# State-space block with a mixture of experts: the inter-chunk decay factors loaded by DMA, the causal mask folded into the size product, two PSUM banks in turn

## The diff under test

- The exponentials of the sizes, `exp(A_cum)`, are computed once for all chunks in the prologue (`e_first`, 128 x 256), stored to DRAM, and loaded by DMA, broadcast over the 128 partitions, into the first half of `LE`, half a sequence (up to 1 MB) at a time. The loads for the next sequence are issued after the `state` steps of chunks 3 and 7. GpSimd waits for these loads and no longer for the exponential.
- The product that made the broadcast sizes is gone. The `exp` step writes one bank of 512 columns, the banks of even and odd chunks take turns, and the exponential reads 512 columns.
- Rows 15 to 127 of `csl` and `csr`, zero before, are filled with rows of the triangle and the mask by GpSimd copies, so that the size product adds most of the mask; the separate mask product covers only the first 14 columns of each head.
- The order of `STEPS` is another one.

```diff
+    NSIZE = 3 + 3 * H
-        first3 = sb("first3", [P, P], bf16)
+        e_first = le_flat[:, 15 * TN:16 * TN]
+        e_rows = nc.dram_tensor("e_rows", (1, NT * H * P), f32, kind="Internal").ap()
...
         STEPS = [
             ('job', 0),
             ('chunk', 0), ('conv', 0),
-            ('chunk', 1), ('conv', 1), ('state', 0), ('square', 1), ('exp', 4), ('conv', 2), ('sum', 1),
-            ('chunk', 2), ('outproj', 1), ('ms', 1), ('chain', 1), ('exp', 5), ('job', 1), ('conv', 3), ('exp', 6),
-            ('newton', 1), ('state', 1), ('conv', 4), ('exp', 7), ('apply', 1), ('conv', 5),
-            ('chunk', 3), ('state', 2), ('silu', 0), ('job', 4), ('back', 0), ('state', 3), ('gate', 0), ('job', 2),
-            ('chunk', 4), ('exp', 8), ('x1', 1), ('conv', 6), ('outproj', 0), ('square', 0), ('conv', 7),
-            ('chunk', 5), ('silu', 1), ('sum', 0), ('conv', 8), ('exp', 9), ('state', 4), ('ms', 0), ('chain', 0),
-            ('job', 3),
-            ('chunk', 6), ('conv', 9), ('exp', 10), ('conv', 10), ('logits', 0), ('conv', 11), ('newton', 0),
-            ('state', 5), ('silu', 2),
-            ('chunk', 7), ('apply', 0), ('job', 5), ('x1', 0), ('state', 6), ('silu', 3), ('back', 1), ('exp', 11),
-            ('state', 7), ('logits', 1), ('gate', 1),
+            ('chunk', 1), ('square', 1), ('conv', 1), ('state', 0), ('exp', 4), ('sum', 1), ('conv', 2),
+            ('chunk', 2), ('outproj', 1), ('exp', 5), ('ms', 1), ('job', 1), ('chain', 1), ('conv', 3), ('state', 1),
+            ('exp', 6), ('newton', 1), ('exp', 7), ('conv', 4), ('apply', 1), ('conv', 5), ('exp', 8),
+            ('chunk', 3), ('state', 2), ('silu', 0), ('job', 4), ('state', 3), ('gate', 0), ('job', 2),
+            ('chunk', 4), ('back', 0), ('x1', 1), ('conv', 6), ('square', 0),
+            ('chunk', 5), ('sum', 0), ('exp', 9), ('conv', 7), ('state', 4), ('outproj', 0), ('silu', 1), ('conv', 8),
+            ('ms', 0), ('chain', 0), ('job', 3),
+            ('chunk', 6), ('exp', 10), ('conv', 9), ('conv', 10), ('newton', 0), ('exp', 11), ('logits', 0),
+            ('conv', 11), ('apply', 0), ('state', 5),
+            ('chunk', 7), ('silu', 3), ('job', 5), ('state', 6), ('back', 1), ('x1', 0), ('silu', 2), ('state', 7),
+            ('gate', 1), ('logits', 1),
         ]
...
-            sp.wait_ge(S["consts_cast"], 1)
+            sp.wait_ge(S["consts_cast"], 4)
...
+            sp.wait_ge(S["pre_exp"], 6)
+            sp.dma_start(e_rows[0, :].rearrange("(a r l) -> r a l", a=2, l=P),
+                         e_first.rearrange("p (a l) -> p a l", a=2)).then_inc(S["e_out"], 16)
             sp.wait_ge(S["rows_out"], 48)
+            sp.wait_ge(S["e_out"], 16)
...
+            def load_e(s, half):
+                HT = TPS // 2
+                lo = 1 - half
+                at = (s * TPS + half * HT + lo) * (H * P)
+                src = e_rows[:, at:at + (HT - lo) * H * P].rearrange("o (t n) -> o t n", n=H * P)
+                sp.dma_start(LE[:, half * HT + lo:(half + 1) * HT, 0, :], src.to_broadcast([P, HT - lo, H * P])
+                             ).then_inc(e_in[half], 16)
+
             load_rows(0, 0)
             load_rows(0, 1)
+            sp.wait_ge(S["p0_tr"], NM)
+            sp.wait_ge(S["consts_cast"], 7)
+            sp.wait_ge(S["fixed_in"], 16 * (TPS + 1))
+            load_e(0, 0)
+            load_e(0, 1)
...
+                    elif what == "state" and proj and k % (TPS // 2) == TPS // 2 - 1:
+                        half = k // (TPS // 2)
+                        sp.wait_ge(S["c_done"], s * TPS + k + 1)
+                        sp.wait_ge(e_in[half], (s + 1) * 16)
+                        load_e(s + 1, half)
...
+                if k == 4:
+                    act.wait_ge(S["pre_dve"], 14)
+                    nc.scalar.activation(e_first, tail_bank[:, 0:TN], ACT.Exp).then_inc(S["pre_exp"], 1)
...
-                        nc.scalar.activation(LE[:, k % TPS, :, :], exp_bank[:, :, :], ACT.Exp).then_inc(S["exp_done"], 1)
+                        nc.scalar.activation(LE[:, k % TPS, 1, :], exp_bank[:, k % 2, :], ACT.Exp).then_inc(S["exp_done"], 1)
...
-            nc.gpsimd.memset(csl[:, :, :], 0.0).then_inc(S["zeroed"], 1)
-            nc.gpsimd.memset(csr[:, :, :], 0.0).then_inc(S["zeroed"], 1)
-            nc.gpsimd.memset(first3[:, :], 0.0).then_inc(S["zeroed"], 1)
-            pool.wait_ge(S["zeroed"], 7)
+            pool.wait_ge(S["zeroed"], 4)
...
+                nc.gpsimd.tensor_copy(maskb[:, :], mask_f).then_inc(S["consts_cast"], 1)
+                nc.gpsimd.tensor_copy(csr[:, :, :].rearrange("p t (h l) -> p (t h) l", h=H),
+                                      mask_f.unsqueeze(1).to_broadcast([P, TPS * H, P])).then_inc(S["consts_cast"], 1)
+                nc.gpsimd.tensor_copy(csl[:, :, :], tri.unsqueeze(1).to_broadcast([P, TPS, P])).then_inc(S["consts_cast"], 1)
...
-                            pool.wait_ge(S["exp_done"], T + 1)
+                            half = k // (TPS // 2)
+                            if k == 1 or k == TPS // 2:
+                                pool.wait_ge(e_in[half], (s + 1) * 16)
...
-                        wait(pe, "exp_done", T)
-                        mm(exp_bank[:, 0, :], first3[:, :], csr[:, j, :], start=True, stop=True)
-                        mm(exp_bank[:, 1, :], csl[:, j, :], csr[:, j, :], start=True, stop=False)
-                        mm(exp_bank[:, 1, :].rearrange("p (h l) -> p h l", h=H), identb[:, :],
-                           maskb[:, :].unsqueeze(1).to_broadcast([P, H, P]),
+                        wait(pe, "exp_done", T - 1)
+                        mm(exp_bank[:, k % 2, :], csl[:, j, :], csr[:, j, :], start=True, stop=False)
+                        mm(exp_bank[:, k % 2, :].rearrange("p (h l) -> p h l", h=H)[:, :, 0:NSIZE - 1], identb[:, :],
+                           maskb[:, 0:NSIZE - 1].unsqueeze(1).to_broadcast([P, H, NSIZE - 1]),
                            start=False, stop=True).then_inc(S["de_done"], 1)
```

More of the change, by code:

```diff
@@ L185, in second_in @@
             return [sx_bank, ys_bank][(g + 1) % 2] if g else proj_bank[1]
+        e_rows = nc.dram_tensor("e_rows", (1, NT * H * P), f32, kind="Internal").ap()
         cs_rows = nc.dram_tensor("cs_rows", (3, NT * H * P), bf16, kind="Internal").ap()
         gd = nc.dram_tensor("gates", (NP, PT * NE, P), f32, kind="Internal").ap()
-        names = """started first_consts consts consts_cast zeroed fixed_in rows_out
+        names = """started first_consts consts consts_cast zeroed fixed_in rows_out e_out
             p0_chain p0_newton p0_tr p0_evac p0_dt pre_exp pre_dve pre_pe
@@ L199, in ssd_moe_block @@
         S = {n: sem(n) for n in names}
+        e_in = [sem(f"e_in{k}") for k in range(2)]
         cs_in = [sem(f"cs_in{k}") for k in range(2)]
@@ L702, in casts @@
                 pool.wait_ge(S["consts"], 16 * len(loads))
+                nc.gpsimd.tensor_copy(maskb[:, :], mask_f).then_inc(S["consts_cast"], 1)
+                nc.gpsimd.tensor_copy(csr[:, :, :].rearrange("p t (h l) -> p (t h) l", h=H),
+                                      mask_f.unsqueeze(1).to_broadcast([P, TPS * H, P])).then_inc(S["consts_cast"], 1)
+                nc.gpsimd.tensor_copy(csl[:, :, :], tri.unsqueeze(1).to_broadcast([P, TPS, P])).then_inc(S["consts_cast"], 1)
                 nc.gpsimd.tensor_copy(fixed[0:3 + 3 * H, :], rows_f[0:3 + 3 * H, :]).then_inc(S["consts_cast"], 1)
-                nc.gpsimd.tensor_copy(first3[0:3, :], rows_f[0:3, H * P:H * P + P]).then_inc(S["consts_cast"], 1)
                 nc.gpsimd.tensor_copy(identb[:, :], ident[:, :]).then_inc(S["consts_cast"], 1)
-                nc.gpsimd.tensor_copy(maskb[:, :], mask_f).then_inc(S["consts_cast"], 1)
                 for c in range(2):
@@ L1217, in sizes @@
                 if k == 4:
-                    pe.wait_ge(S["consts_cast"], 6)
+                    pe.wait_ge(S["consts_cast"], 7)
                     pe.wait_ge(S["fixed_in"], 16 * (TPS + 1))
```

## The computation

```python
zxbcdt = u @ in_proj_w                 # z, xBC, dt
xBC = silu(causal_conv1d(xBC, conv_w, conv_b))
dt  = softplus(dt + dt_bias);  A = -exp(A_log)
A_cum = cumsum(dt * A)                 # inside a chunk
L      = exp(A_cum[l] - A_cum[s]) for s <= l, else 0
Y_diag = ((C @ B.T) * L) @ (x * dt)
states = B.T @ (exp(A_cum[last] - A_cum) * x * dt), carried from chunk to chunk
Y_off  = exp(A_cum[l]) * (C @ state)   # by head
y = Y_diag + Y_off + D * x;  g = rmsnorm(y * silu(z)) @ out_proj_w
```

## The kernel as it stood

| | |
|---|---|
| median of 3 runs | 620.7 us (618.57 to 620.8) |
| the profiled execution | 621.33 us, span 619.1 us |
| PE busy | 521.0 us (84%) |
| DVE busy | 448.0 us (72%) |
| ACT busy | 385.1 us (62%) |
| POOL busy | 347.8 us (56%) |
| mean granted TensorE clock | 0.947 of full speed |
| chain that ended last | PE 43%, DVE 25%, POOL 11%, ACT 10%, issue 9% |

### Profiler output for the unedited kernel

One profiled execution on the slowest core, in us unless ns is written; L12 is line 12 of the kernel. 1 busy time (PEld: TensorE's weight loads), 2 busy tenths in 40 slices (PEclk: granted clock), 3 DMA queues, 4 the chain that ended last, 5 costly groups with the idle time before them and its releaser, 6 DMA issues.

```text
span 619.1 us, 10825 instructions
## 1 busy us (share of the span) xinstructions
PE 521.0 (84%) x3390; PEld 355.8 (57%) x3390; DVE 448.0 (72%) x1311; ACT 385.1 (62%) x609; POOL 347.8 (56%) x799
## 2 busy tenths in 40 slices
PE   0779357979989889989989989986996899999993
PEld 0558114646656656656656656664774577777773
DVE  5681508769879779779779779778775677777655
ACT  0773546765876876876876876884334565565652
POOL 5852004546656656656656656657866355555443
PEclk9996559989999999999999999997997999999998
DMA  9500000000000000000000000000601667666641
GB/s 249 115 2 7 13 6 2 1 20 3 19 20 3 19 19 4 19 20 3 19 20 3 19 20 3 18 19 3 156 18 40 140 154 173 157 146 146 160 109 51
DMA packets 35971, 32.69 MB, mean 53 GB/s; under 512 B 7131, under 2 KB 25356, under 8 KB 35915
## 3 DMA queue, kind: packets, MB, share of 16 engines
q1 hardware_dynamic: 34667, 31.53, 20.4%
q10 hardware_dynamic: 1248, 0.48, 0.3%
HBM read 23.05 MB, written 4.65 MB: 45 GB/s over the span
## 4 chain that ended last, share of the span: by engine, by line
PE 43%; DVE 25%; POOL 11%; ACT 10%; issue 9%; DMA 2%; SPq 1%; POOLq 0%; DVEq 0%; ACTq 0%
DVE xbc L986 10%; PE proj L1309 8%; PE proj L1363 8%; PE sx_bank L1390 5%; PE ys_bank L1291 4%; PE ys_bank L1390 4%; DVE st L887 3%; DVE LE L974 3%; POOL xn_tile L792 2%; ACT LE L570 2%; DVE Xdt L967 2%; ACT L570 2%; PE ys_bank L1282 1%; PE tail_bank L1247 1%; DVE mv L890 1%
## 5 line engine op out<-in xcount | busy, mean ns | idle before, releaser
L986 DVE SCALAR_TENSOR_TENSOR xbc<-proj,cw,xbc 128x1021 f32<-128x1021 f32 (+2 forms) x90 | 115.0, 1278 | 13.3 <-ACT xbc L581 11.9
L1309 PE MATMUL proj<-xT_all,w_in 128*128 128x512 f32 x180 | 93.5, 644 | 15.8 <-DVE xbc L986 15.2
L773 POOL TENSOR_TENSOR Xw<-Xdt,dec_all 128x256 f32<-128x256 f32 x56 | 34.4, 614 | 125.6 <-DVE Xdt L967 125.6
L570 ACT ACTIVATE LE<-exp_bank 128x1024 f32<-128x1024 f32 x64 | 65.6, 1024 | 23.4 <-PE exp_bank L1262 23.2
L644 ACT ACTIVATE exp_bank<-proj,b 128x512 f32<-128x512 f32 x64 | 42.4, 663 | 48.5 <-PE proj L1363 37.3
L766 POOL TENSOR_TENSOR LE<-LE,xbc 128x512 f32<-128x512 f32 x56 | 71.3, 1273 | 0.0
L1363 PE MATMUL proj<-xT_all,w 128*128 128x512 f32 x128 | 64.0, 599 | 1.8 <-ACT exp_bank L644 1.7
L581 ACT ACTIVATE xbc<-proj,cb,cw 128x1024 f32<-128x1024 f32 x30 | 36.2, 1205 | 39.7 <-PE proj L1309 39.7
L1309 PEld LDWEIGHTS proj<-xT_all,w_in 128*128 128x128 f32 x180 | 32.8, 199 | 45.9 <-issue 24.8
L1291 PE MATMUL ys_bank<-LE,Xdt 128*64 128x128 f32 x512 | 52.6, 290 | 0.3 <-DVE gbuf L1000 0.3
L994 DVE TENSOR_TENSOR St<-ys_bank,Sd 128x256 f32<-128x256 f32 x48 | 20.2, 421 | 42.1 <-PE ys_bank L1291 35.9
(11 more groups left out here) (210 smaller groups left out, 1297.5 us busy)
## 6 DMA issues: line engine op xcount, KB each, us to landing
zs<-gates SPq DMA_DIRECT2D x16, 512.0 KB, 5.7
LE<-gates SPq DMA_DIRECT2D x16, 512.0 KB, 6.5
x_all<-in_u SPq DMA_DIRECT2D x16, 256.0 KB, 5.7
x_all<-on SPq DMA_DIRECT2D x16, 256.0 KB, 2.3
out_dram<-LE SPq DMA_DIRECT2D x15, 256.0 KB, 2.4
csl<-cs_rows SPq DMA_DIRECT2D x48, 4.0 KB
w<-in_W SPq DMA_DIRECT2D x2, 256.0 KB
w_in<-in_in_proj_w ACTq DMA_DIRECT2D x1, 386.0 KB, 4.2
```

The source lines that it names most:

```text
L570: nc.scalar.activation(LE[:, k % TPS, :, :], exp_bank[:, :, :], ACT.Exp).then_inc(S["exp_done"], 1)
L986: nc.vector.scalar_tensor_tensor(y, seq_cols[pair_of(s, JOBS.index(c))][:, 0:SEQ - late], cw[:, c, i:i + 1], y, ALU.mult, ALU.add).then_in ...
L1309: last = mm(seq_pair[pair_of(s, k)][:, m, :], w_in[:, col:col + P], xT_all[:, at:at + MW], start=True, stop=True)
```

## Timing with the edit

The kernel now needs 0.65% less time.

| | before | after |
|---|---|---|
| median of 6 runs | 620.68 us (618.57 to 621.81) | 616.67 us (614.96 to 618.16) |
| the profiled execution | 621.33 us, span 619.1 us | 618.16 us, span 616.3 us |

The kernel became 0.65% faster: the ratio is 0.9935, with a 95% interval of 0.9916 to 0.9954. I had forecast 610.5 us, so the gain of 4.0 us is 40% of the 10.2 us expected, and the time lies inside the stated range of 601 to 620.

The account below looks back on a forecast made before the run. The prediction took a pass to be set by waits between nearly loaded engines, PE nearest the limit, then DVE. 620.7 - 8.4 (passes) - 1 (last scan) - 1 (hand-over) gave about 610; it predicted 610.5 us, between 601 and 620.

Parts of the forecast that it names:

- PE is nearest to the limit, so less TensorE and ScalarE work shortens a pass by 1.2 us, 8.4 us over seven.: Seven passes: 2.8 us less PE and 3.3 us less ACT work each, much becoming idle time; 1.2 us gained a pass.
- 1 us gained in the last scan.: Last scan, after the seven passes: the lighter exp step was to save 1 us there.
- 1 us gained at the hand-over.: Prologue hand-over: first product slips from 80.4 to about 85.4 us, four exponentials take 3 us; net 1 us earlier.
- The broadcast loads hide.: Passes: broadcast loads, 2 MB a pass, start half a pass ahead and should cost no time.
- The other side: the new order starves VectorE, or the tables fall worse.: Passes lose 0.5 us each, prologue 2 us to late rows and first broadcast load: 626 us; chance of slower 0.12.
- The sum.: Whole kernel: 620.7 less 8.4 for passes, 1 for last scan, 1 for hand-over, about 610 us.

## Afterwards

### Why the prediction was right in direction and wrong in size

**The main cause of what was measured.** The kernel gained 4.0 us, 620.7 to 616.7, because TensorE may now run an exp step while ScalarE still reads the bank of the step before, and because the list of steps was rearranged to use that. In the profiled pair the seven passes gave 5.4 us and the hand-over from the prologue 2.8, and the last scan with the experts took 3.9 back. With nothing but the old wait put back (TensorE waits for the exponential of the chunk before) the kernel after took 639.8 us, 22 to 23 us more, and the hand-over 22.5 us instead of 19.0. The new order alone, in the kernel before, took 657.6 us, 36 us more than before; there TensorE waited 9.9 us in two passes for ScalarE's exponentials, against 1.1 us in the kernel after. In both of these runs the granted clock also fell to 0.62 or lower for about 3 us or more in nearly every pass, where it stood at 1.00 after, so that their cost is the wait and the lower clock together. Neither part is of much use without the other: the banks and loads with the old order took 619.9 us with full products, which is not clear of the time before, and 624.0 us with the lighter ones.

**"PE is nearest to the limit, so less TensorE and ScalarE work shortens a pass by 1.2 us, 8.4 us over seven."** This is the step that failed. A pass from the second to the sixth became 0.45 us shorter, and the seven together 5.4 us: 2.7 in the first, 0.45 in each of the next five, 0.5 in the last. The direction came out right for another cause, and that was luck. With three full products a chunk again and an exponential of 0.79 us instead of 0.60 the kernel took 616.1 us, no more than the 616.7 without them, and seven passes took 315.9 us against 316.0. So the 2.3 us of TensorE work and the 1.5 us of ScalarE work given back in a pass were worth nothing there; the other 2.1 us of ScalarE's was not given back. What I failed to do was to follow the chain of waits. In the pass that I had looked at, the exp step stood on it with only 0.66 us, and when it went, the 1.24 us of TensorE work at that place was replaced by a wait of 1.01 us for VectorE's reading of the state. In the other six passes the chain also led through two exponentials of 0.7 to 0.9 us, and these left it too; but the pass without them had been just as long, 46.34 us, so another chain of the same length, through VectorE and GpSimd, stood ready. That this second chain is what held the gain down is argued from the two traces. That GpSimd's part of it sets the pass in the kernel after is shown: four GpSimd operations taken out of it, 1.1 us, shortened each of passes 2 to 6 by 1.11 us, more than all 6 us of TensorE and ScalarE work a pass had done. (The whole kernel went from 616.7 to 607.6 us by that edit, but it also takes operations out of the prologue and the experts; seven passes gave 5.0 us of it.) Busy shares (PE 41 of 46 us, POOL 30) pointed the other way.

**Where the 5.4 us of the passes come from.** By the runs, the banks, loads and shorter exponential with the old order and full products took seven passes from 321.4 to 319.5 us; the new order on top, with an exponential of 0.79 us, took them to 315.9; leaving out the added work again changed nothing (316.0). Half of the order's 3.6 us lies in the first pass, and there the granted clock differs: it stood at 1.00 all through that pass after, and fell before the change (windows of 3 us that begin 36 us into the pass, before and then after).

```profile
129.28:132.28 3.00, 3.00 (x11) 1.41 (x11) 0.94 (x3) 1.81 (x4) 2.65 (x3) 0.61 0.00 0
```

```profile
128.03:131.03 3.00, 1.96 (x25) 1.39 (x25) 0.94 (x3) 2.99 (x4) 1.60 (x2) 1.00 0.05 20
```

The first pass took 42.1 to 42.3 us in the four profiles with the new order and free banks in which the clock held, and 43.8 us in the one in which it fell (the run with fewer GpSimd operations); with the old order it fell in all three, and the pass took 44.1 to 44.8 us. So by an estimate from these runs the clock is about 1.6 us of the first pass's 2.7; what made it hold with the new order is not shown.

**"1 us gained in the last scan."** This step missed by as much: the last scan and the experts took 3.9 us longer, 208.3 us against 204.4. Two parts are seen. The new order ends a pass with SiLUs, so that the routing's exponential needs a table load of 1.28 us that was not there before, and the next chunk began 1.0 us later, in every profile with the new order and in none with the old. And chunk 3 began 9.8 us behind chunk 2 instead of 8.1, with the granted clock at 0.50 there. That second part needs both the new order and the lighter exp step: it was 9.6 us or more in all five kernels that have both, 8.5 us with the work given back, 8.4 us with the old order and the light step, and 8.4 us with the new order in the kernel before. So less TensorE and ScalarE work costs about 1.3 us there. The clock was higher with the work given back, but that it is the cause is likely and not shown apart. With the old order this whole part took 205.3 us, with light or with full products. Up to about 1.3 us of the 3.9 is scatter: in two other runs with the same steps in this part, one with small broadcast loads and one in which GpSimd waits for the exponential, it took 207.0 and 208.3 us.

**"1 us gained at the hand-over."** It was 2.8 us. The delay was foreseen well: the row loads were issued at 83.75 us, 6.3 us later than before (5.0 forecast, and 1.6 of it came with the whole timeline). The four exp steps were foreseen well too: 3 us forecast, and about 3.1 measured from the first product, at about 86.5 us, to the end of the last exponential, instead of 10.2. The slip is in the forecast's own sum, which by its figures gives 2.2 us (85.4 + 3 = 88.4 against 90.6) and not 1. The projection behind the steps was also quicker, 2.7 against 3.4 us, with a granted clock of 0.70 against 0.52 in it.

**"The broadcast loads hide."** Right: with 1 partition instead of 128 loaded in the passes, seven passes took 315.97 us, the same. The page of the profile gives a 1 MB load 4.9 us from issue to landing, and it has half a pass of lead. The loads move 1.75 MB a pass, not the 2 MB of the forecast.

**"The other side: the new order starves VectorE, or the tables fall worse."** The table load did fall worse, but at one place outside the passes, for 1 us in all. Within the passes the new order was the gain and not the danger, given the two banks.

**The sum.** The forecast of 610.5 was 6.2 us too low. By the two traces, the passes gave 3.0 us less than forecast and the last part 4.9 us less, and the hand-over gave 1.8 us more, 6.0 us together. The pair of traces also differs by 1.6 us ahead of the hand-over, by the clock, which the medians do not share in full.

**What is left open.** No run has the long exponential, of 1.02 us, together with two banks and the new order, nor the TensorE products alone given back in the kernel after.

### What to carry to other kernels

Before pricing removed work by its engine's busy time, find it on the chain of waits of the stage that repeats, and look at what would wait in its place; here 3.8 of the 6 us of work that the change took out of a pass were given back at no cost, and 1.1 us on the chain was worth 1.1 us. Look at more than one pass: passes of equal length had different chains here. Count a second buffer as a licence to reorder, and judge it only together with the order that uses it: the buffer with the old order took 619.9 or 624.0 us here, the new order without it 657.6, both together 616.7. When TensorE loses work that filled its waits, check the granted clock at those places, and check which function table each section leaves for the next.

### What the runs showed of the hardware

- Less TensorE work can make a kernel slower through the clock. With the old order, taking about 2.3 us of products out of a pass (619.9 to 624.0 us, and 46.16 to 47.67 us for a middle pass) let the granted clock fall behind the middle of each pass, to 0.66 in the window of one; a projection there took 3.47 us instead of 1.96. The four products of a projection took 1.98 us at a granted clock of 1.00 (2.4 GHz) and 3.42 us in a stretch at 0.52 (nearly all at the lower level, 1.2 GHz). The Trainium skill ("TensorE: Matmul & The Clock Gate", HAM oscillation — how this bites in real kernels) tells of a loop whose products are too short for the wait that follows, so that each round starts at the low clock; the trace agrees in that the clock fell anew in every pass, once in each, though here TensorE waited for GpSimd (2.3 us ahead of the fall) and not for a DMA.
- The clock in the prologue differs from run to run for kernels that are nearly the same up to there: the copy near the end of that stage came between 70.0 and 73.5 us, a scatter almost as large as the 4.0 us that the change gained.
- Moving 12 MB by broadcast loads, during the passes, into a buffer that the engines work on changed no pass by more than 0.02 us.
